# Two bfloat16 pieces of a running place: from interleaved columns and one product to separate planes and two accumulating products

## The edit

The pieces are stored as two planes, each laid out like `run` (block by block, keys side by side), where they were interleaved for each key. Both engines that split `run` now write with unit stride. TensorE reads the 25 values of one key and one piece with a stride of one plane row (`cols` elements). Each key takes two products of 25 columns, accumulated in PSUM, where it took one product of 50 columns. VectorE multiplies 400 values of a chunk in one instruction, where it took two of 400, and the reduction reads 400 values, where it read 800.

```diff
-            pieces = r.sb("pieces", [NP, cols, 2, NT], BF16)
-            picked = self.XT_room[0:parts, NT * cols // 2:NT * cols // 2 + wide * 2 * NT]\
+            pieces = r.sb("pieces", [NP, 2, NT, cols], BF16)
+            picked = self.XT_room[0:parts, NT * cols // 2:NT * cols // 2 + wide * NT]\
...
-            rank_ps = [r.ps(f"rank_ps{h}", [parts, 2, 512]) for h in range(2)]
+            rank_ps = [r.ps(f"rank_ps{h}", [parts, wide, NT]) for h in range(2)]
...
-                    tt(pieces[:, :, 1, t], run[:, t, :], pieces[:, :, 0, t], ALU.subtract).then_inc(cut, 1)
+                    tt(pieces[:, 1, t, :], run[:, t, :], pieces[:, 0, t, :], ALU.subtract).then_inc(cut, 1)
...
-                    for b in range(2):
-                        at = slice(wide * n + 8 * b, wide * n + 8 * (b + 1))
-                        own.fire(tt(picked[:, 8 * b:8 * (b + 1), :].rearrange("p k (q t) -> p k q t", q=2),
-                                    rank_ps[n % 2][:, b, 0:16 * NT].rearrange("p (k q t) -> p k q t", q=2, t=NT),
-                                    bc(hot_lo[:, :, at].rearrange("p t k -> p k t").unsqueeze(2), (parts, 8, 2, NT)),
-                                    ALU.mult))
-                    own.join()
+                    own(tt(picked, rank_ps[n % 2][:],
+                           hot_lo[:, :, wide * n:wide * (n + 1)].rearrange("p t k -> p k t"), ALU.mult))
...
-                        last = nc.tensor.matmul(rank_ps[n % 2][:, k // 8, (k % 8) * 2 * NT:(k % 8 + 1) * 2 * NT],
-                                                hot_t[n % 2][:, k, :],
-                                                pieces[:, wide * n + k, :, :].rearrange("p q t -> p (q t)"),
-                                                start=True, stop=True)
+                        for q in range(2):
+                            last = nc.tensor.matmul(rank_ps[n % 2][:, k, :], hot_t[n % 2][:, k, :],
+                                                    pieces[:, q, :, wide * n + k], start=(q == 0), stop=(q == 1))
...
-                    nc.scalar.copy(pieces[:, :, 0, t], run[:, t, :]).then_inc(rounded, 1)
+                    nc.scalar.copy(pieces[:, 0, t, :], run[:, t, :]).then_inc(rounded, 1)
```

## The computation

```python
src, dst = (edge_index[0], edge_index[1])
...
e_max = jax.ops.segment_max(e, dst, num_segments=M)
ee = jnp.exp(e - e_max[dst])
denom = jax.ops.segment_sum(ee, dst, num_segments=M)
```

## The kernel as it stood

| what | us |
| --- | --- |
| time, median of 3 runs (7753.21 to 7764.87) | 7761.47 |
| profiled execution, its own time | 7763.68 |
| profiled execution, its span | 7761.9 |
| TensorE matmul busy | 3741.7 (48%) |
| VectorE busy | 3780.2 (49%) |
| ScalarE busy | 1483.4 (19%) |
| GpSimd busy | 3890.5 (50%) |
| second call, from VectorE's first split of the pieces to its last start of it | 487.6 to 531.5 |
| second call, GpSimd's scatters, first to last start | 282.5 to 593.6 |

### Profiler output for the unedited kernel

The page is one execution under the profiler, slowest core; times in us unless marked ns, Lnnn a source line. Parts: engine busy times, 40 slices in busy tenths (PEclk is TensorE's granted clock), DMA queues, the critical chain, the costliest instruction groups (busy, mean ns, idle before and its releaser), DMA issues. The chain is left out here.

```text
span 7761.9 us, 68578 instructions
## 1 busy us (share of the span) xinstructions
PE 3741.7 (48%) x16222; PEld 2777.0 (36%) x16223; DVE 3780.2 (49%) x8491; ACT 1483.4 (19%) x4558; POOL 3890.5 (50%) x3395
## 2 busy tenths in 40 slices
PE   3323467357277534495466666416982001010156
PEld 3322244246144434374334334316871000000045
DVE  7785466511344346422477777540113455555543
ACT  3131355212000110111043343212220000000011
POOL 0480677164577237576133343016632888888600
PEclk9999676679566755698676676658996555555568
DMA  1211444046233101111344444105652444444300
GB/s 67 85 54 62 126 121 123 25 126 184 77 103 102 44 11 20 28 23 16 111 127 125 122 136 124 61 19 156 198 164 68 123 131 129 132 130 128 108 16 24
DMA packets 451793, 723.48 MB, mean 93 GB/s; under 512 B 174969, under 2 KB 318027, under 8 KB 443479
## 3 DMA queue, kind: packets, MB, share of 16 engines
q0 software_dynamic: 225952, 375.98, 19.2%
q1 hardware_dynamic: 198352, 320.89, 12.4%
q10 hardware_dynamic: 27300, 24.49, 1.0%
HBM read 599.82 MB, written 120.29 MB: 93 GB/s over the span
## 5 line engine op out<-in xcount | busy, mean ns | idle before, releaser
L1561 POOL DMA_INDIRECT L2g_edges_other<-L2g_table,L2g_edges_picks x416 | 426.0, 1024 | 808.5 <-PE L2g_edges_sum_ps L1665 522.4
L889 POOL DMA_INDIRECT L3g_edges_other<-L3g_other,L3g_edges_record x400 | 548.1, 1370 | 251.0 <-DMA L3g_edges_record<-src_records 129.7
L1133 PE MATMUL L3g_edges_rpe_ps<-L3g_rpe,L3g_edges_attr_t 19*125 19x256 f32 x800 | 104.3, 668 | 1163.4 <-ACT L3g_edges_attr_t L918 1163.4
L893 POOL DMA_INDIRECT L3g_edges_keyrow<-L3g_keys,L3g_edges_record x400 | 513.1, 1283 | 123.4 <-issue 123.4
L1561 POOL DMA_INDIRECT L0g_edges_other<-L0g_other,L0g_edges_picks x416 | 442.2, 1063 | 240.0 <-issue 116.4
L1381 POOL DMA_INDIRECT L1g_edges_other<-L1g_rows,L1g_edges_picks x416 | 405.3, 974 | 196.5 <-issue 113.4
L1133 PEld LDWEIGHTS L3g_edges_rpe_ps<-L3g_rpe,L3g_edges_attr_t 19*125 19x125 f32 x800 | 60.2, 316 | 1190.9 <-ACT L3g_edges_attr_t L918 1183.1
L1405 PE MATMUL L1g_edges_sum_ps<-L1g_edges_other,L1g_edges_hot 128*125 128x257 f32 x832 | 373.4, 597 | 205.0 <-DMA L1g_edges_other<-L1g_rows,L1g_edges_picks 122.9
L889 POOL DMA_INDIRECT L1f_gat_edges_other<-L1f_gat_other,L1f_gat_edges_record x256 | 249.2, 973 | 311.3 <-DMA L1f_gat_edges_record<-gate_records 230.1
L1615 ACT ACTIVATE L2g_edges_other<-L2g_edges_other 128x64 f32<-128x64 f32 x1664 | 399.8, 333 | 0.1
L1665 PE MATMUL L2g_edges_sum_ps<-L2g_edges_other,L2g_edges_hot 128*125 128x260 f32 x832 | 351.5, 555 | 37.2 <-DVE all_XT L1787 19.3
(11 more groups left out here) (887 smaller groups left out, 10151.4 us busy)
## 6 DMA issues: line engine op xcount, KB each, us to landing
L3g_edges_states<-L3g_edges_state SPq DMA_DIRECT2D x50, 1125.0 KB
L2f_experts_tiles_w1s<-in_L_ffn_W SPq DMA_DIRECT2D x34, 1024.0 KB
L2f_experts_tiles_w2s<-in_L_ffn_W SPq DMA_DIRECT2D x34, 1024.0 KB, 6.4
L0f_experts_tiles_w1s<-in_L_ffn_W SPq DMA_DIRECT2D x34, 512.0 KB, 4.7
L0f_experts_tiles_w2s<-in_L_ffn_W SPq DMA_DIRECT2D x34, 512.0 KB
L2g_edges_kinds<-to_dst_types SPq DMA_DIRECT2D x26, 512.0 KB
L0g_edges_hot_t<-to_dst_local_rows SPq DMA_DIRECT2D x13, 1000.0 KB
L2g_edges_hot_t<-to_dst_local_rows SPq DMA_DIRECT2D x26, 500.0 KB
```

Source lines behind the costliest of these rows:

```text
L889: pool.indirect_dma_start(other[h][:, k, :], None, other_table, bass.IndirectOffsetOnAxis(ap=other_index[h](k), axis=0)).then_inc(gathered ...
L893: pool.indirect_dma_start(keyrow[h][:, k, :], None, key_table, bass.IndirectOffsetOnAxis(ap=key_index[h](k), axis=0)).then_inc(gathered[h] ...
L1561: pool.indirect_dma_start(other[h][:, k, 0:rows_w], None, table, bass.IndirectOffsetOnAxis(ap=picks[h][:, k:k + 1], axis=0)).then_inc(gath ...
```

## Measured

The edit hardly moved the run time (+0.34%).

The changed kernel takes 7779.97 us (median of 7 runs), the kernel before 7755.19 us in the same series: ratio 1.0034, 95% interval 1.0022 to 1.0045. It is 25 us slower, where -32 us was forecast. The profiled execution has a span of 7780.4 us, after 7761.9 us.

What follows compares the result with a forecast made beforehand. It took both touched stretches to be on the path, the split bound by strided writes and the second loop paced by a ring. -52 + 20 = -32 us gave 7729 us, between 7706 and 7755.

Steps and rivals of the forecast that it cites:

- the rest of the program: Everything after the places are known: taken to wait for them and so merely start earlier, with no term in the sum.
- Splitting the running places: Casts and subtractions in both calls: unit-stride writes would take some 32 and 20 us off, 52 us together.
- The ring of load, one-hot and products in the second loop: Second loop, load to products to load two chunks on: 32 products instead of 16 cost 20 us in both calls.
- The way to slower that was named: Second loop: strided reads cost 0.24 us a product, loops lose about 115 us, time 7824 us; chance of slower overall 0.10.

## Looking back

### Why the prediction was wrong

Forecast were 7729 us, 32 us less than before: 52 us saved by writing the pieces side by side, 20 us lost by the doubled products, and nothing for the rest of the program. Measured were 7779.97 us, 25 us more than the kernel before in the same series.

- **The step that failed: the rest of the program was put at nothing.** The forecast took it, without a reason, that all later stages merely start earlier. But the change removes 41 VectorE instructions, and so moves VectorE's code of every later stage. The hardware loop over the edges of layer 2, much later in the program, then loaded code again in each turn: ten waits of up to 7.9 us at its head, 73.8 us in all, one at each jump back, with 51 code packets of 8,192 bytes where the kernel before loaded 2. The stage took some 76.6 us longer and turned a gain of 57.6 us at its beginning into a loss of 19 us. With 41 instructions' worth of filler ahead of it (VectorE memsets of one element, placed where VectorE idles) the changed kernel took 7715.07 us (the kernel before 7752.93), and filler alone, without the change, brought the kernel before to 7827.21 us, with the same waits.
- **The Trainium skill has such a rule** (Runtime: NRT & Kernel Launch, "Instruction fetch mechanics"): a taken branch to code that is not in the engine's window forces a fetch before execution goes on. The traces agree: the ten waits stand at the head of the loop, behind its ten jumps back. The same section gives refills of 16 KiB; the packets of the queue that followed VectorE's code here have 8,192 bytes, and the measurement decides.
- **Splitting the running places (the step in which ScalarE and VectorE cut each place into two pieces): right in size.** Forecast were 52 us for contiguous writes in place of strided ones. VectorE's first instruction of the ranking loop moved by 20.7 us within the first call and by 33.6 us within the second: 54.3 us. The subtractions fell from 46.1 to 12.2 us of busy time in the larger call. One reading on the way was wrong: the forecast had VectorE's subtractions paced by ScalarE's casts. In the kernel before the last cast starts at 518.2 us and VectorE's last subtraction at 531.5, without idle time between subtractions: it ran 13 us behind, and it kept its 1.8 us each when the casts were over. ScalarE's casts before (duration ns, first and last start us):

```profile
L535 ACT CAST place_src_pieces<-place_src_run x25: 2026/2357/2537, 474.6 to 518.2; 125x400 bf16<-125x400 f32 x25
```

- **The ring of load, one-hot and products in the second loop: right in kind, somewhat too dear.** Forecast were 20 us lost in both calls together because 32 products stand in it instead of 16, with half of their growth entering each chunk. Each chunk of the larger call grew from 4.6 to 5.1 us, and VectorE's wait for the load from 25.1 to 62.7 us, so the time that VectorE saved in this loop was indeed turned into waiting. The products of a chunk grew by 1.7 us (32 of 0.112 instead of 16 of 0.119), the chunk by 0.5, so less than half entered. Up to the finished places, 43.3 us earlier than before, the loops lost 54.3 - 43.3 = 11 us, nearly all of it in the larger call; the forecast had 10 to 25 us there and 0 to 8 in the smaller one.
- **The way to slower that was named did not occur.** It was that strided reads of the pieces slow TensorE to 0.24 us a product, as in the loop that counts the edges. They took 0.112 us, less than the contiguous 50-column product's 0.119 us, and 0.051 us in the smaller call. The 0.24 us of that first loop go with its strided weights: a weight load takes 328 ns there, and 229 ns with contiguous weights in the second loop, while the other operand is now read with a stride in both.
- **TensorE's clock followed, it did not lead.** In the layer 2 loop the granted clock (a share of full speed) was 0.69 before and 0.64 after, so a smaller share of the time at 2.4 GHz and more at 1.2 GHz. It was 0.69 again with the change and the old code position, and 0.64 without the change and with the moved code: behind such a wait TensorE stands idle, 5.5 us in the one shown.

With the later code at its old place, then, the change is worth about what was forecast: 38 us of median time, the filler's own time included (ratio 0.9951, 0.9934 to 0.9967), 48.5 us by the spans of the two profiled executions. It lost that and 25 us more by where it left other code.

### What to carry to other kernels

When a change adds or removes instructions ahead of a long hardware loop on the same engine, look for code packets and unexplained waits at that loop's head before you judge the change; some tens of harmless instructions ahead of the loop can give the time back. Compare traces by stage: a difference that arises in a stage which the change doesn't touch has another cause than the one that was argued. And in a loop that is paced by a ring through a transfer, time saved on an engine outside the ring's critical step only becomes waiting, and time added inside the ring counts in part (here, with two buffers, 1.7 us more of products lengthened a chunk by 0.5 us).

### What the runs showed of the hardware

- VectorE's hardware loop of layer 2 either runs for over 800 us without any code loading, or loads code in each turn, five packets of 8,192 bytes, and waits about 7.4 us at each jump back (73.8/10). Which of the two it is was set by the place of the code: with VectorE's later code where the kernel before has it the loop doesn't load, with that code 41 instructions earlier or 87 later it does. These two places lie 128 instructions apart, which fits packets of 128 instructions of 64 bytes, but with three places tried a repeat is not shown, nor how much code the engine keeps. VectorE's loop of layer 0 loads and waits in all five kernels (3 waits, 10.0 to 10.4 us), so a loop may do so at each of these places.
- Half the columns (25 instead of 50) together with a stride of the moving operand left the pace of these small products nearly as it was: 0.112 and 0.119 us with weights of 125 columns, 0.051 (26.2/512) and 0.053 us (13.6/256) with weights of 128 columns, all at a granted clock of 1.00. So the pace went with the weights, by a factor of two. Weight loads are busy for 87.1 of the 89.6 us of the changed products, so a price of the stride may lie hidden behind them; and weights of 125 columns also start at other distances in memory (250 bytes instead of 256), which was not tried apart.
- With strided two-byte access to the pieces (ScalarE writes one, VectorE reads it and writes the other) both engines took 1.84 us for 400 values (46.1/25), with contiguous access 0.49 and 0.52 us (VectorE 12.2/25, ScalarE 13.1/25).
- The moved code also gained time elsewhere: from the finished places to layer 2 the lead over the kernel before grew by 9 to 14 us in the three kernels with the moved code, by 4 us in the one with the code put back. Its cause was not looked for.
